# A dense step of a graph layer dealt anew over the four engines, with one extra product of 256 columns

**Profiler page.** One profiled execution on the slowest core, in us unless ns is written; L12 is line 12 of the kernel. 1 busy time (PEld: TensorE's weight loads), 2 busy tenths in 40 slices (PEclk: granted clock), 3 DMA queues, 4 the chain that ended last, 5 costly groups with the idle time before them and its releaser, 6 DMA issues.

```text
span 1083.4 us, 24831 instructions
## 1 busy us (share of the span) xinstructions
PE 943.9 (87%) x6322; PEld 776.6 (72%) x6322; DVE 834.3 (77%) x3370; ACT 612.8 (57%) x2194; POOL 767.9 (71%) x798
## 2 busy tenths in 40 slices
PE   5899999999999999999986787645988988889893
PEld 4678888888888888888875676534867676667672
DVE  6989999999999999999886666641576666766684
ACT  2278888888888888888896565541111111111121
POOL 5688888888888888888726555655456666666653
PEclk9699999999999999999999878875989989999897
DMA  6255655666666656656643222211011111111110
GB/s 195 79 149 184 196 192 183 190 198 184 190 190 192 194 184 191 190 184 192 191 147 88 66 68 71 63 37 38 18 29 34 37 36 38 39 39 37 38 38 23
DMA packets 80165, 125.38 MB, mean 116 GB/s; under 512 B 15662, under 2 KB 31240, under 8 KB 79991
## 3 DMA queue, kind: packets, MB, share of 16 engines
q1 hardware_dynamic: 62838, 94.59, 26.4%
q0 software_dynamic: 15744, 29.71, 11.3%
q10 hardware_dynamic: 1536, 0.56, 0.3%
HBM read 56.85 MB, written 70.48 MB: 118 GB/s over the span
## 4 chain that ended last, share of the span: by engine, by line
PE 65%; issue 12%; DVE 8%; ACT 5%; another core or an unknown queue 5%; POOL 2%; DMA 1%; DVEq 0%; ACTq 0%; SPq 0%; POOLq 0%
PE ps L462 19%; PE ps L558 11%; PE ps L514 9%; PE ps L459 6%; PE ps L498 5%; PE ps L508 4%; PE ps L573 4%; ACT work L654 2%; PE ps L487 2%; PE ps L483 2%; DVE work L1014 2%; PE ps L583 1%; PE ps L465 1%; DVE agg_now L1023 1%
## 5 line engine op out<-in xcount | busy, mean ns | idle before, releaser
L462 PE MATMUL ps<-w_cen,xT 128*128 128x128 f32 x1768 | 280.7, 297 | 0.0
L462 PEld LDWEIGHTS ps<-w_cen,xT 128*128 128x128 f32 x1768 | 231.0, 199 | 52.5 <-issue 52.5
L558 PE MATMUL ps<-work,w_cen 128*128 128x256 f32 x784 | 201.6, 412 | 5.8 <-issue 5.7
L558 PEld LDWEIGHTS ps<-work,w_cen 128*128 128x128 f32 x784 | 157.1, 206 | 38.6 <-issue 12.1
L357 POOL DMA_INDIRECT out_rows<-outb,scat_i x98 | 98.6, 1006 | 100.8 <-ACT outb L695 77.6
L654 ACT ACTIVATE work<-work,st 128x128 f32<-128x128 f32 x394 | 163.8, 485 | 3.4 <-issue 1.8
L685 ACT COPY xT<-ps 128x256 f32<-128x256 f32 x49 | 18.2, 372 | 237.8 <-remote 128.6
L357 POOL DMA_INDIRECT x_table<-work,scat_i x98 | 100.1, 1021 | 71.7 <-ACT work L654 45.7
L514 PE MATMUL ps<-w_cen,work 128*128 128x128 f32 x984 | 140.1, 287 | 9.5 <-ACT y_root L674 5.2
L1014 DVE TENSOR_TENSOR work<-ps,xT 128x1024 f32<-128x1024 f32 x98 | 118.8, 1213 | 34.6 <-remote 23.4
L902 DVE BATCH_NORM_STATS2 bn<-ps 128x6 f32<-128x128 f32 x369 | 85.0, 285 | 74.2 <-remote 32.6
(11 more groups left out here) (139 smaller groups left out, 1729.4 us busy)
## 6 DMA issues: line engine op xcount, KB each, us to landing
rows<-in_x SPq DMA_DIRECT2D x97, 256.0 KB
x_table<-work SPq DMA_DIRECT2D x97, 256.0 KB
out_rows<-outb SPq DMA_DIRECT2D x97, 256.0 KB
x_dst_table<-x_dst SPq DMA_DIRECT2D x98, 64.0 KB
rows<-x_dst_table SPq DMA_DIRECT2D x24, 256.0 KB
y_root<-in_type_line SPq DMA_DIRECT2D x12, 192.0 KB
rows<-in_x,src_i POOLq DMA_INDIRECT x98
x_dst<-in_x,dst_i POOLq DMA_INDIRECT x98
```

Source lines behind the costliest of these rows:

```text
L462: last = pe.matmul(bank[:, cols(m, m + 1)], xT[:, 1 - b, m, :], w_cen[:, w, :], start=False, stop=not edge, skip_group_check=True)
L558: last = pe.matmul(MT[b][:, 0:PAIR * D], w_cen[:, W_BASE + m, :], prod[:, b, m, :, :].rearrange("p t d -> p (t d)"), start=(m == 0), stop= ...
```

**Timings so far.**

- time, median of 3 (lowest, highest): 1084.24 us (1080.11, 1085.82)
- profiled execution: its time, its span: 1085.24 us, 1083.4 us
- busy share of the span: TensorE, VectorE, ScalarE, GpSimd: 87%, 77%, 57%, 71%
- granted TensorE clock, mean over the span: 0.932
- rate of all DMA, mean: 116 GB/s

**Reference program.**

```python
# layer 0
edge = x[src] * (1 + softplus(coeff_raw) * edge_weight[:, None])
pooled = relu(layer_norm(edge @ pool_w + pool_b, ln_pool_g, ln_pool_b))
agg = maximum(segment_max(pooled, dst), 0)
h = relu(layer_norm(concatenate([x, agg]) @ final_w + final_b, ln_final_g, ln_final_b))
x1 = _layernorm(x + h)
# layer 1 (relational, 8 bases)
aggs = [segment_sum(x1[src] * comp[edge_type][:, b:b+1], dst) for b in range(8)]
feat = concatenate([stack(aggs) / maximum(deg, 1), x1])
out = _layernorm(x1 + feat @ weight.reshape(-1, 128) + bias)
```

**Modification.** In each step:

- TensorE: the second dense product (gain folded in, with its bias) is gone; the plain product now alternates between two PSUM banks. The edge product gets its bias, and the transposed edge values their beta, by small bfloat16 products that add to the same bank. Before the transposes of a dense step stands one float32 product of 256 columns into 256 unused columns of their two banks, which nobody reads. The order of the parts in a step is another one.
- ScalarE: the four scaled writes of the dense output are gone; instead it squares and sums the dense product (four) and the edge product (one) for the row variance.
- VectorE: five bn_stats and the scaling of the edge product are gone, and so is the single multiply of 512 columns by the reciprocal deviation; instead come four scaled products with the gain, one multiply of 512 columns that writes the dense output, and one quarter of x1. The LayerNorm of a product and its residual come one step later than before.
- GpSimd: a quarter of x1 and the edge beta are gone; it scales the gathered edge rows instead. The gathers no longer carry a bounds check and run three steps ahead.
- The loop over dense steps begins four steps later, and so four more steps are unrolled ahead of it.

The setup of the constants follows from this and is left out below.

```diff
-    LOOP_A = 2 * SLOTS
+    LOOP_A = 3 * SLOTS
...
+            def scale_src(t):
+                slot = t % SLOTS
+                pool.wait_ge(src_in[slot], 16 * (t // SLOTS + 1))
+                r = rows[:, slot, SRC, :]
+                pool.tensor_tensor(r, r, e_scale[:, t:t + 1].broadcast_to([P, D]), ALU.mult).then_inc(S["scaled"], 1)
...
-                if pool_shares(s, 4):
-                    pool.wait_ge(S["dve_m"], s - 3)
-                    need(pool, S["pe_c"], s - 5)
-                    if is_dense(s, 6):
-                        pool.wait_ge(x1_stored[b], 16 * since(0, s, 4 + b, 2))
-                    pool.tensor_scalar(x1[:, b, CH - 1, :], hn[:, (s - 4) % SLOTS, CH - 1, :],
-                                       st[:, 7, ROOT - 1:ROOT], st[:, 3, CH - 1:CH], ALU.mult, ALU.add) \
-                        .then_inc(S["pool_x"], 1)
...
-                if is_tile(s, 1):
-                    pool.wait_ge(S["dve_te"], s)
-                    q = pooled[:, b, :]
-                    pool.tensor_tensor(q, q, vec_raw[:, BET_P, :], ALU.add).then_inc(S["pool_p"], 1)
-                if is_dense(s, 1):
-                    pool.wait_ge(S["dve_t"], s)
-                    h = hn[:, (s - 1) % SLOTS, :, :]
...
+                if is_dense(s, 3):
+                    pool.wait_ge(S["dve_t"], s - 2)
+                    h = hn[:, (s - 3) % SLOTS, :, :]
                     pool.tensor_tensor(h, h, vec_raw[:, BET_F:BET_F + 1, :].broadcast_to([P, CH, D]),
                                        ALU.add).then_inc(S["pool_b"], 1)
-                if is_tile(s, -2):
-                    t = s + 2
-                    need(pool, S["pe_a"], s - 1)
-                    gather_src(t)
+                if is_tile(s, -3):
+                    t = s + 3
                     if t >= SLOTS:
                         pool.wait_ge(dst_stored[t % SLOTS], 16 * since(0, t, t % SLOTS, SLOTS))
                     gather_dst(t)
+                    need(pool, S["pe_a"], s)
+                    gather_src(t)
+                if is_tile(s, -1) and s > 0:
+                    scale_src(s + 1)
...
-                if is_dense(c, 1):
-                    pe.wait_ge(S["act_a"], s)
-                    need(pe, S["dve_h"], s - 1)
-                    dense_products(HD, 0, W_TOP, 0).then_inc(S["pe_b"], 1)
...
-                if is_dense(c, 1):
-                    need(pe, S["dve_t"], s - 1)
-                    dense_products(HG, 1, W_GAM, 0).then_inc(S["pe_bg"], 1)
...
+                if is_group(c, 0):
+                    need(pe, S["act_a"], s)
+                    pe.wait_ge(rows_in[slot], 16 * since(i, c + SLOTS, slot, SLOTS))
+                    if is_tile(c, 0):
+                        pe.wait_ge(*((S["first_scaled"], 1) if c == 0 else (S["scaled"], s)))
+                    if is_dense(c, 2):
+                        pe.matmul(XT[:, cols(6, 8)], w_cen[:, W_TOP, :],
+                                  w_cen[:, W_TOP:W_TOP + 2, :].rearrange("p w d -> p (w d)"), start=True, stop=True)
+                    for m in range(CH + 1 if is_tile(c, 0) else CH):
+                        last = pe.transpose(XT[:, cols(m, m + 1)], rows[:, slot, m, :], ident[:, :])
+                    last.then_inc(S["pe_a"], 1)
...
+                if is_group(c, 1):
+                    pe.wait_ge(S["act_a"], s)
+                    need(pe, S["dve_t"], s - 2)
+                    pe.matmul(H[1 - b], ones3[:, :], bias3[:, :], start=True, stop=False, skip_group_check=True)
+                    for m in range(CH):
+                        last = pe.matmul(H[1 - b][:, cols(m, m + 1)], xT[:, 1 - b, m, :], w_cen[:, W_TOP, :],
+                                         start=False, stop=is_dense(c, 1), skip_group_check=True)
+                        if not is_dense(c, 1):
+                            last = pe.matmul(H[1 - b][:, cols(m, m + 1)], agg_now[:, 1 - b, m, :],
+                                             w_cen[:, W_BOT, :], start=False, stop=True, skip_group_check=True)
+                    last.then_inc(S["pe_b"], 1)
+                if is_tile(c, 2):
+                    pe.wait_ge(S["dve_te"], s - 1)
+                if is_tile(c, 4):
+                    pe.wait_ge(S["dve_scan"], s - 3)
+                if is_tile(c, 3):
...
+                    pe.wait_ge(S["dve_te"], s - 2)
+                    pe.matmul(PT, edge_beta3[:, :], ones3[:, :], start=True, stop=False, skip_group_check=True)
+                    pe.matmul(PT, pooled[:, 1 - b, :], ident[:, :], start=False, stop=True, skip_group_check=True) \
+                        .then_inc(S["pe_cp"], 1)
+                if is_tile(c, 1):
+                    pe.matmul(HE, ones3[:, :], pool_bias3[:, :], start=True, stop=False, skip_group_check=True)
+                    pe.matmul(HE, xT[:, 1 - b, SRC, :], w_cen[:, W_POOL, :],
+                              start=False, stop=True, skip_group_check=True).then_inc(S["pe_e"], 1)
...
+                def squared(bank, kind):
+                    for m in range(CH):
+                        last = nc.scalar.activation(junk[:, kind * CH + m, :], bank[:, cols(m, m + 1)], ACT.Square,
+                                                    accum_out=squares[:, b, kind * CH + m:kind * CH + m + 1])
+                    return last
...
+                if is_dense(c, 6):
+                    act.wait_ge(S["pe_d"], s - 5)
+                    squared(Y[b], 1).then_inc(S["act_y"], 1)
...
-                if is_dense(c, 7):
-                    act.wait_ge(S["act_q"], s)
...
-                    for m in range(CH):
-                        last = nc.scalar.activation(outb[:, b, m, :], Y[1 - b][:, cols(m, m + 1)], ACT.Copy,
-                                                    scale=st[:, 7, ROOT + m:ROOT + m + 1])
-                    last.then_inc(S["act_o"], 1)
...
+                if is_group(c, 1):
+                    act.wait_ge(S["pe_b"], s)
+                    squared(H[1 - b], 0).then_inc(S["act_h"], 1)
+                if is_tile(c, 1):
+                    act.wait_ge(S["pe_e"], s)
+                    nc.scalar.activation(junk[:, 2 * CH, :], HE, ACT.Square, accum_out=squares[:, b, 2 * CH:2 * CH + 1]) \
+                        .then_inc(S["act_e"], 1)
...
-                if is_group(c, 1):
-                    dve.wait_ge(S["pe_b"], s)
-                    bank = HD if is_dense(c, 1) else H[1 - b]
-                    for m in range(CH):
-                        last = own.mark(dve.bn_stats(bn[:, m, :], bank[:, cols(m, m + 1)])) if m < CH - 1 \
-                            else dve.bn_stats(bn[:, m, :], bank[:, cols(m, m + 1)]).then_inc(S["dve_h"], 1)
-                if is_tile(c, 1):
-                    dve.wait_ge(S["pe_e"], s)
-                    hp_at = own.mark(dve.scalar_tensor_tensor(hp[:, :], HE, e_scale[:, bass.ds(s - 1, 1)],
-                                                              vec_cen[:, 2, :], ALU.mult, ALU.add))
...
-                    own.mark(dve.bn_stats(bn[:, SRC, :], hp[:, :]))
...
+                stats, fresh = 2 <= c <= GROUPS + 3, is_group(c, 3)
+
+                def stats_of(m):
+                    if fresh:
+                        own.mark(dve.bn_stats(bn[:, RES + m, :], hn[:, (c - 3) % SLOTS, m, :]))
+
+                if stats:
+                    own.need(own.count)
+                    first = moments(RES, TOP)
+                    own.mark(dve.tensor_tensor(st[:, 3, RES:TOP], bn[:, RES:TOP, 1], bn[:, RES:TOP, 4], ALU.add))
+                    read_at = own.count
+                if fresh:
+                    if is_dense(c, 3):
+                        dve.wait_ge(S["pool_b"], s - 2)
+                    h = hn[:, (c - 3) % SLOTS, :, :].rearrange("p c d -> p (c d)")
+                    dve.scalar_tensor_tensor(h, h, 0.0, rows[:, (c - 3) % SLOTS, 0:CH, :].rearrange("p c d -> p (c d)"),
+                                             ALU.max, ALU.add).then_inc(S["dve_v"], 1)
+                if stats:
+                    own.need(first)
+                    at = spread(RES, TOP)
+                    if is_group(c, 2):
+                        dve.wait_ge(S["act_h"], s - 1)
                     if is_dense(c, 7):
                         dve.wait_ge(S["act_y"], s - 6)
...
+                    if is_tile(c, 2):
+                        dve.wait_ge(S["act_e"], s - 1)
+                    own.mark(dve.scalar_tensor_tensor(st[:, 5, TOP:EDG + 1], squares[:, 1 - b, :], 1.0 / D,
+                                                      eps[:, 0:1].broadcast_to([P, EDG + 1 - TOP]), ALU.mult, ALU.add))
                     own.need(at)
...
+                    at = variance(RES, TOP)
+                if fresh:
+                    own.need(read_at)
+                    dve.wait_ge(S["dve_v"], s - 2)
+                stats_of(0)
+                if stats:
                     own.need(at)
...
+                    dve.reciprocal(st[:, 6, :], st[:, 5, :]).then_inc(S["dve_q"], 1)
+                stats_of(1)
```

(138 more changed lines are left out.)

207 lines of the change are left out of this document (64 added, 143 removed).

**After the run.** The kernel now needs 4.1% more time.

The changed kernel takes 1127.26 us (median of 10), the kernel before 1083.45: ratio 1.041, 95% interval 1.0375 to 1.0445. It is slower by 4%, where 4% faster was forecast. The profiled execution took 1119.06 us, its span is 1117.3 us.

What follows compares the result with a forecast made beforehand. The prediction took VectorE to set a dense step of about 5.0 us, ScalarE and TensorE close behind. 1084 less 29 (dense steps) less 12 (edge stage), second layer unchanged, gave 1043 us, range 1010 to 1085.

Steps and rivals of the forecast that it cites:

- the sum: Whole kernel: 1084 less 29 for the dense steps and 12 for the edge stage, 1043 us.
- TensorE sets the pace, and the second product's 1.40 us leave it: Dense steps: TensorE binds the 5.30 us step; the second product's 1.40 us leave, TensorE then needs about 4.6 us.
- VectorE sets a step of about 5.0 us: Dense steps: VectorE at 4.7 to 4.9 us, waits near 5.0, sets the step; 0.3 x 98 = 29 us off.
- GpSimd gets lighter: Dense steps: GpSimd has less work after the change; no size given.
- The granted clock stays near full: Dense steps: TensorE works about 0.9 of the time, and its granted clock is expected near full.
- The reverse case: Dense steps: gaps lower TensorE's clock, 4.6 us becomes 5.7, kernel about 1110 us; slower by over 0.5% given 0.11.
- The extra product costs 0.54 us on an engine that no longer binds: Dense steps: the unread 256 columns add about 0.54 us to TensorE, which no longer binds alone.
- 12 us off the edge stage: Edge stage: statistics one step later loosen chains of waits between engines; 12 us off 25 groups of about 7 us.
- The second layer: Second layer: keeps its 365 us.

**Why the prediction was wrong.**

**The main cause is a thing the sum had no term for: where VectorE's loop lies in instruction memory.** The forecast was 1043 us and 4% faster; measured were 1127 and 4.1% slower. The dense steps run in loops of eight steps, and in the changed kernel each jump back of VectorE's loop stopped it for 4.8 us, nine times, 41.9 us. With the loop loaded at the start of a block of 256 instructions, and none of its instructions changed, the kernel took 1088.8 us in place of 1127.3 (ratio to the kernel before 1.008 in place of 1.041). The other way round, the kernel before with its loop loaded so that it ends 137 instructions into the next block got ten stops, 31.7 us, and took 1119.1 us (ratio 1.037). What moved the loop in the changed kernel is what stands ahead of it, the longer setup and four more unrolled steps: 317 VectorE instructions in the built program, 225 before. At which place in a block it came to lie there was not measured. The Trainium skill ("Runtime: NRT & Kernel Launch", section Instruction fetch mechanics) has instructions fetched in blocks of 256, two of which are held, and a taken branch to a block no longer held waits for a fetch. The traces agree: 78 packets on the instruction queue against 29 before and 34 with the loop at a block's start, and one packet inside each stop. They add that crossing a block's end is not enough: 286 instructions from a block's start end 30 past its end and did not stop. Which distance is too far no run shows.

**"TensorE sets the pace, and the second product's 1.40 us leave it": right, but what came in was undersized.** TensorE was busy 148.95 of 150 us before, and without the stops and the extra product 134.62. With the stops gone and the extra product in, its busy time was 5.16 us a step (144.58/150 x 5.35), where 4.6 was forecast. The two small products for the edges' bias and beta were put at 0.2 us together, an estimate from no row; they took 0.23 each. The extra product was put at 0.54; its records cover 39.7/59 = 0.67 us a step, and without it busy time is 134.62/150 x 5.26 = 4.72 us, 0.44 less. ScalarE came close to its forecast of 4.7: 136.12/150 x 5.35 = 4.86 us.

**"VectorE sets a step of about 5.0 us": the engine was right, the size was off, and this is the second failed step.** Without the stops a step took 5.35 us, as long as before (5.31), and VectorE was busy 143.58 of 150 us. VectorE's own work was priced rightly, 4.90 us where GpSimd hardly adds, against 4.7 to 4.9 forecast. What was missing is that a quarter of x1 moved to VectorE, where it fell upon GpSimd's addition of beta: priced at 0.3 us, it took 0.61 in 96 of 123 groups and always ended 0.14 to 0.16 us behind the addition. It was the last thing in VectorE's step, and TensorE and ScalarE waited for it. Both halves of this cost were shown, from a ratio of 1.008 with the stops gone. With the addition cut to 8 of 128 columns and the quarter left where it is, VectorE's work fell from 5.12 to 4.90 us a step and the kernel to a ratio of 0.978. With the quarter moved ahead of the scaled products, VectorE's work stayed at 5.13 us, its waits went, and the kernel fell to 0.987. "GpSimd gets lighter" was true (133.46 us busy of 150, then 106.14 with the stops gone) and did not help, because what counted was when its long addition ran. The Trainium skill ("SBUF — State Buffer", section Who interferes with whom) says that a VectorE instruction with two SBUF inputs, or in a two-port mode, which a tensor_scalar can enter, shares a port pair with GpSimd and that the later one waits for the whole instruction. The traces agree: the quarter waited for the addition's end, and tensor_scalar in its place, which ended 0.08 us behind the addition in the same 96 groups, took 0.528 us on the mean and gained nothing.

**"The granted clock stays near full": nearly.** It was 0.95 from 300 to 450 us, with dips to 0.50 behind each stop, and 1.00 once the stops were gone, with or without the extra product. The reverse case named a lower clock and 1110 us: the time was near by luck, since the mechanism was not this. Removing the stops gave back 43.1 us in 85 steps against 41.9 us of idle time, which leaves about 1 us for all dips, less than two single traces can tell. In the kernel before, with the stops put in by the loop's place alone, 85 steps took 40.6 us more for 31.7 us of idle time, so there the stops cost more than they last.

**"The extra product costs 0.54 us on an engine that no longer binds": right for the kernel as it stands.** With the stops gone, taking it out gave 9.9 us, 0.1 us a step. It need not hold once the quarter's delay is gone: with the quarter early, or with GpSimd's addition cut, TensorE was busy 148.15 and 148.96 of 150 us at full clock, and no run took the product out there.

**"12 us off the edge stage": not seen with certainty.** From the last dense residual sum to the last of all it took 167.0 us before, 161.5 after, and 167.6 with the loop at a block's start. Other traces of the changed kernel, with small edits and the loop at a block's start, have 161.2 to 171.1, so 5 us are no finding. No run tested this part. The second layer, which the sum left at 365 us, took 364.1 from the last residual sum to the end before and 354.8 after; the kernel before took 360.0 there in its other trace.

**What to carry to other kernels.**

When code is added ahead of a hardware loop, or its body changes, look in the trace for an "issue" wait before the first instruction of a pass, and at the packet count of the instruction queue; compare deals of work only with the loop loaded at the same place. An operation that reads SBUF twice on VectorE costs what GpSimd's neighbour in time makes of it: give it a place in the step where GpSimd is not in a long elementwise operation, above all when other engines wait for it. Work added to hold TensorE's clock is worth it only if a trace shows the clock low without it.

**What the runs showed of the hardware.**

- A loop of 286 instructions on VectorE, and one of 297, each ran without stops in one place and with 2.9 to 4.8 us per jump back in another. That moved one kernel from a ratio of 1.008 to 1.041, and the other by 37 us.
- TensorE at 134.62 us busy of 150, with many short gaps, kept its full clock. Behind the stop shown, after 0.71 us busy from 324.0 to 326.3 us, its granted clock was 0.50 from 326.3 to 333.1 us and full again from there.
- VectorE's quarter of x1 (128 x 128, scalar_tensor_tensor) took 0.34 us by itself and 0.61 when it began during GpSimd's addition of 512 columns, and ended 0.14 to 0.16 us behind it.
- GpSimd's indirect gathers wait too. With the quarter moved early, the 60 gathers of x_dst from 150 to 500 us that began during VectorE's residual sum of 512 columns, two inputs from SBUF, took 1.55 us in place of 1.04 and ended 0.92 us after that sum.
